# First feed-forward layer of a two-layer decoder: routed rows gathered per expert instead of dense experts

**Profiler page.** One profiled execution on the slowest core, in us unless ns is written; L12 is line 12 of the kernel. 1 busy time (PEld: TensorE's weight loads), 2 busy tenths in 40 slices (PEclk: granted clock), 3 DMA queues, 4 the chain that ended last, 5 costly groups with the idle time before them and its releaser, 6 DMA issues.

```text
span 967.7 us, 24161 instructions
## 1 busy us (share of the span) xinstructions
PE 859.7 (89%) x8276; PEld 693.5 (72%) x8276; DVE 589.6 (61%) x1610; ACT 480.3 (50%) x948; POOL 214.3 (22%) x187
## 2 busy tenths in 40 slices
PE   5478999999999889999999857999999999879996
PEld 3256777777776569999999735676767676648896
DVE  5866777777877574534345546667777777564332
ACT  3244565656564664323233425555656565644553
POOL 3543222212222024242425235110101011000000
PEclk9699999999999989999999978899999999888999
DMA  7956798888876120202020298567787786100001
GB/s 208 214 153 138 156 175 161 168 171 164 163 150 142 47 64 7 69 1 69 0 99 1 88 230 223 115 128 160 142 153 147 146 156 126 28 1 1 18 17 34
DMA packets 133604, 107.19 MB, mean 111 GB/s; under 512 B 64934, under 2 KB 127030, under 8 KB 133534
## 3 DMA queue, kind: packets, MB, share of 16 engines
q1 hardware_dynamic: 130566, 102.77, 49.3%
q10 hardware_dynamic: 2976, 3.61, 1.3%
HBM read 76.82 MB, written 29.29 MB: 110 GB/s over the span
## 4 chain that ended last, share of the span: by engine, by line
PE 54%; DMA 18%; SPq 8%; DVE 7%; issue 6%; ACT 4%; POOL 2%; ACTq 0%; DVEq 0%; POOLq 0%
PE ps L1370 27%; DMA cT<-in_ctxT 11%; PE ps L1433 8%; DMA QS<-mp 4%; PE ps L1459 4%; PE ps L1492 3%; PE ps L1482 3%; SPq L330 3%; SPq L316 2%; PE ps L1478 2%; DMA scr_q<-qp 1%; PE ps L1381 1%; DVE mx L1121 1%; PE ps L1409 1%; PE ps L1516 1%
## 5 line engine op out<-in xcount | busy, mean ns | idle before, releaser
L753 ACT ACTIVATE prob<-ps 128x400 f32<-128x400 f32 (+1 forms) x384 | 183.1, 499 | 76.9 <-PE ps L1482 70.3
L1459 PE MATMUL ps<-KS,QS 96*100 96x361 bf16 x512 | 167.0, 342 | 25.3 <-DMA QS<-scr_q 11.1
L1117 DVE CUSTOM_DVE_ANT_0 ps<-ps,biasq 100x361 f32<-100x361 f32 x256 | 135.1, 544 | 57.8 <-PE ps L1459 52.9
L1121 DVE TENSOR_REDUCE mx<-ps 100x1 f32<-100x361 f32 x256 | 127.6, 529 | 68.2 <-PE ps L1459 66.8
L1482 PEld LDWEIGHTS ps<-QS,KS 98*128 98x128 bf16 x1536 | 108.8, 100 | 43.8 <-issue 9.9
L1482 PE MATMUL ps<-QS,KS 98*128 98x100 bf16 x1536 | 133.7, 210 | 2.7 <-ACT prob L753 2.7
L1433 PE MATMUL ps<-cT,wk 128*128 128x361 f32 x256 | 104.8, 521 | 30.7 <-DMA cT<-in_ctxT 21.4
L1459 PEld LDWEIGHTS ps<-KS,QS 96*100 96x100 bf16 x512 | 64.7, 128 | 60.8 <-issue 19.8
L549 POOL TENSOR_TENSOR kp<-kr,kp 128x722 bf16<-128x722 f32 x32 | 47.6, 1487 | 233.5 <-ACT kp L724 233.5
L1433 PEld LDWEIGHTS ps<-cT,wk 128*128 128x128 f32 x256 | 48.9, 209 | 54.6 <-issue 25.0
L1274 DVE TENSOR_TENSOR hlo<-hh,hhi 128x400 fp32r<-128x400 f32 x88 | 51.2, 583 | 58.2 <-ACT hhi L961 53.7
(11 more groups left out here) (161 smaller groups left out, 1787.6 us busy)
## 6 DMA issues: line engine op xcount, KB each, us to landing
scr_k<-kp SPq DMA_DIRECT2D x96, 180.5 KB, 5.0
KS<-scr_k SPq DMA_DIRECT2D x64, 270.8 KB, 3.7
cT<-in_ctxT SPq DMA_DIRECT2D x32, 361.0 KB, 4.9
KS<-scr_k SPq DMA_DIRECT2D x64, 180.5 KB, 4.0
scr_q<-qp SPq DMA_DIRECT2D x48, 200.0 KB, 3.1
QS<-scr_q SPq DMA_DIRECT2D x64, 150.0 KB, 4.1
wbc<-scr_w SPq DMA_DIRECT2D x16, 400.0 KB
KS<-scr_k SPq DMA_DIRECT2D x64, 90.2 KB, 4.2
```

Source lines behind the costliest of these rows:

```text
L753: nc.scalar.activation(prob[0:KROWS[t], t, hg, :], ps[0:KROWS[t], c % 2, 0:HQ * S], ACT.Exp).then_inc(a["exp"], 1)
L1117: nc.vector.tensor_tensor_reduce(ps[0:S, banks[h % len(banks)], 0:S2], ps[0:S, banks[h % len(banks)], 0:S2], biasq[p][:, :], 1.0, -3.0e38, ...
L1121: nc.vector.reduce_max(mx[:, h:h + 1], ps[0:S, banks[h % len(banks)], 0:S2], axis=AX.X).then_inc(a["max"], 1)
L1459: mm(ps[0:S, banks[h % len(banks)], 0:S2], QS[p][0:SROWS, h, :], KS[p][0:SROWS, h * S2:(h + 1) * S2], start=True, stop=True).then_inc(a["s ...
```

**Old kernel.**

| what | value |
| --- | --- |
| median of 3 runs | 964.24 us (961.29 to 964.9) |
| the profiled execution, its own time | 969.46 us |
| its span | 967.7 us |
| PE busy | 859.7 us (89%), 8276 matmuls |
| PEld busy | 693.5 us (72%) |
| VectorE busy | 589.6 us (61%) |
| ScalarE busy | 480.3 us (50%) |
| GpSimd busy | 214.3 us (22%) |
| mean granted TensorE clock | 0.956 of full speed |
| chain that ended last | PE 54%, DMA 18%, SPq 8%, DVE 7%, issue 6%, ACT 4%, POOL 2% |

**Reference program.**

```python
logits = x @ W_gate_router                      # x: layer norm of the residual, [1600, 256], 8 experts
scores = jax.nn.sigmoid(logits)
_, sel = jax.lax.top_k(scores + expert_bias, 2)
top_scores = jnp.take_along_axis(scores, sel, axis=1)
top_scores = top_scores / (top_scores.sum(-1, keepdims=True) + EPS)
shared = jax.nn.silu(x @ Wg_s) * (x @ Wu_s) @ Wd_s          # 256 -> 192 -> 256
h = jax.nn.silu(jnp.einsum('nd,edf->enf', xr, Wg)) * jnp.einsum('nd,edf->enf', xr, Wu)
out_all = jnp.einsum('enf,efd->end', h, Wd)                 # F = 192
routed = out_all[exp, jnp.arange(exp.shape[0])] * w[:, None]
out = shared.at[tok].add(routed)
```

**Change tried.** Feed-forward 0 takes each row only through the shared expert and its two own. TensorE counts, for every row and expert, how many earlier rows chose it (a triangular matmul), and VectorE turns the counts into addresses and into a table of 32 tiles of 128 rows (25 if all were full, and 7 for rounding up). GpSimd scatters the normalised rows to lists in DRAM with 32 indirect DMAs; a tile is loaded from a row address in a register, turned on TensorE, and multiplied with the weights of the expert that a second register names. Now the rows stand still and the weights move: 6 matmuls of 384 columns up, 6 of 256 columns down, and 4 transposes for a tile. The shared expert is 16 more such items of 100 rows, without the row transposes: 12 run before the routed tiles and 4 after. Results go to DRAM, GpSimd gathers them with 32 indirect DMAs, VectorE adds them with their weights, and only then come the statistics, norms and queries of attention 1. Weights are split in 14 pieces, six of their low parts on GpSimd during attention 0, eight pieces during the first eight items.

```diff
+TM = P
+NT = B * S * 2 // TM + E - 1
+REGION = B * S + TM
+NSH = 12
+NI = B + NT
+FH = F // 2
...
+        scr_x = dram("scr_x", [E * REGION, D], F32)
+        scr_y = dram("scr_y", [NT * TM, D], F32)
...
+        def shared(n):
+            return n < NSH or n >= NSH + NT
...
+            def rows_load(i):
+                if i >= 3:
+                    sp.wait_ge(s0["xT"], START + i - 2)
+                r = nc.values_load(x_row[0:1, i:i + 1], engines=(mybir.EngineType.SP,), min_val=0, max_val=E * REGION - TM,
+                                   skip_runtime_bounds_check_because=COUNTED_ROWS)
+                sp.dma_start(xg[i % 3][:, :], scr_x[bass.ds(r, TM)]).then_inc(s_xg[i % 3], 16)
+
+            def rows_store(i):
+                sp.wait_ge(s0["y_copied"], START + i + 1)
+                sp.dma_start(scr_y[i * TM:(i + 1) * TM], yt[i % 2][:, :]).then_inc(s_yst[i % 2], 16)
...
+            sp.wait_ge(s0["tab"], START + NTAB)
+            sp.wait_ge(s_scat, 16 * 2 * B)
+            sp.wait_ge(s_zero, 16 * (1 + E))
+            for i in range(6):
+                rows_load(i)
+            for i in range(NT):
+                if i + 6 < NT:
+                    rows_load(i + 6)
+                rows_store(i)
...
+            def gather(b):
+                p = b % SLOTS
+                if b >= SLOTS:
+                    pool.wait_ge(s0["x"], START + B + 2 * (b - SLOTS + 1))
+                for j in range(2):
+                    nc.gpsimd.indirect_dma_start(yg[:, p, j, :], None, scr_y,
+                                                 bass.IndirectOffsetOnAxis(yposi[:, j, b:b + 1], 0)).then_inc(s_gat[p], 16)
...
+                    gather(0)
                     k3(l, 1)
-                    norm(Q1, GE)
-                    split_q(1)
-                    k3(l, 2)
-                    split_q(2)
-                    split_q(3)
+                    for g in range(NG):
+                        for b in range(g * GB, (g + 1) * GB):
+                            if b > 0:
+                                gather(b)
+                            if b == 2 * GB + SLOTS - 1:
+                                k3(l, 2)
+                        norm(Q1, g)
...
-            def scale_hidden(g, last):
-
-                for i in range(2, NFT0):
-                    pool.wait_ge(s0["gu"], START + NFT0 * g + i + 1)
-                    pool.wait_ge(s0["y"], START + NFT0 * g + i - 1)
-                    e = (i - 2) * P // F
-                    pool.wait_ge(s_wbc[e // 2], 16 + 16 * (g + 1))
-                    own = scaled(NFT0 - 1) * g + scaled(i - 1)
-                    if i > 2:
-                        pool.wait_ge(s0["h"], START + own)
-                    if ((i - 2) * P + P - 1) // F == e:
-                        nc.gpsimd.tensor_tensor(hh[i % 2][:, :], gu[i % 2][:, :], wbc[:, e, :], ALU.mult).then_inc(s0["h"], 1)
...
+            def scatter(b):
+                pool.wait_ge(sn["xn"], START + B * F0 + b + 1)
+                for j in range(2):
+                    nc.gpsimd.indirect_dma_start(scr_x, bass.IndirectOffsetOnAxis(posi[:, j, b:b + 1], 0),
+                                                 xn4[:, b, :], None).then_inc(s_scat, 16)
+
+            for part in range(2):
+                pool.wait_ge(s0["rt"], START + NRT * part + 11)
+                for b in range(PARTS[part][0] * GB, PARTS[part][1] * GB):
+                    scatter(b)
...
+                    act.wait_ge(s_scat, 16 * 2 * B)
...
+            def token_high(n):
+
+                act.wait_ge(s0["up"], START + max(n - 1, 0))
+                act.wait_ge(s0["xl"], START + max(n - 1, 0))
+                if shared(n):
+                    b = batch_of(n)
+                    act.wait_ge(sn["xT"], START + NG * F0 + b // GB + 1)
+                    nc.scalar.activation(xTh[n % 2][:, :, 0:S], xT[:, :, b * S:(b + 1) * S], ACT.Copy).then_inc(s0["xh"], 1)
                 else:
-                    act.wait_ge(s0["h"], START + scaled(NFT0 - 1) * g + scaled(i))
-                nc.scalar.activation(hhi[i % 2][0:rows, :], hh[i % 2][0:rows, :], ACT.Copy).then_inc(s0["hi"], 1)
-
-            def group0(g, first, last):
-                for i in range(NFT0):
...
+            def rows_out(n):
+
+                i = slot_tile(n)
+                act.wait_ge(s0["y"], START + n + 1)
+                act.wait_ge(s_yst[i % 2], 16 * (i // 2))
+                nc.scalar.activation(yt[i % 2][:, :], ps[:, 4 + n % 2, 0:D], ACT.Copy).then_inc(s0["y_copied"], 1)
...
+            def positions(part):
+
+                r = s0["rt"]
+                b0, b1 = (g * GB for g in PARTS[part])
+                bs, sh, base = slice(b0, b1), [S, b1 - b0, E], NRT * part
+                dve.wait_ge(s0["cnt"], START + 2 * part + 1)
+                nc.vector.tensor_tensor(place[:, bs, :], ps[0:S, 7 - part, 0:(b1 - b0) * E].rearrange("s (b e) -> s b e", e=E),
+                                        bc(regions[:, :].unsqueeze(1), sh), ALU.add).then_inc(r, 1)
                 dve.wait_ge(r, START + base + 8)
-                nc.vector.reduce_sum(wsum[:, bs], wsel[:, bs, :], axis=AX.X).then_inc(r, 1)
+                nc.vector.tensor_tensor(bsc[:, bs, :], oh[:, 0, bs, :], place[:, bs, :], ALU.mult)
+                nc.vector.tensor_tensor(mx8[:, bs, :], oh[:, 1, bs, :], place[:, bs, :], ALU.mult).then_inc(r, 1)
                 dve.wait_ge(r, START + base + 9)
-                nc.vector.tensor_scalar(wsum[:, bs], wsum[:, bs], ROUTE_EPS, None, ALU.add).then_inc(r, 1)
+                nc.vector.reduce_sum(pf[:, 0, bs], bsc[:, bs, :], axis=AX.X)
+                nc.vector.reduce_sum(pf[:, 1, bs], mx8[:, bs, :], axis=AX.X).then_inc(r, 1)
...
+                nc.vector.scalar_tensor_tensor(x_row[:, :], ei[:, :], float(E), row[:, :], ALU.is_lt, ALU.mult).then_inc(t, 1)
...
+            def combine(g):
+
+                dve.wait_ge(s0["rt"], START + 2 * NRT + NROWS + 10)
+                for b in range(g * GB, (g + 1) * GB):
+                    p = b % SLOTS
+                    dve.wait_ge(s_gat[p], 32 * (b // SLOTS + 1))
+                    for j in range(2):
+                        dve.wait_ge(s0["x"], START + B + 2 * b + j)
+                        nc.vector.scalar_tensor_tensor(x_sb[:, b, :], yg[:, p, j, :], wj[:, j, b:b + 1], x_sb[:, b, :],
+                                                       ALU.mult, ALU.add).then_inc(s0["x"], 1)
+                    stats(Q1, b, s0["x"], B + 2 * b + 2)
...
+            def items(a, b):
+                token_low(a)
+                token_low(a + 1)
+                if a == 0:
+                    dve.wait_ge(s_const, NCONST)
+                    route(0)
+                for n in range(a - 1, b + 1):
+                    if n + 1 < b:
+                        gate_up(n + 1)
+                    if a <= n < b:
+                        act_low(n)
+                    if n + 3 < b:
+                        token_low(n + 3)
+                    if n - 1 >= a and shared(n - 1):
+                        add_shared(n - 1)
+                    if n == AT_NORM - 1:
+                        norm(F0, GE)
+                    if n == AT_PLACES:
+                        positions(0)
+                    if 0 <= n < NPIECES - NPOOL:
+                        low_piece(NPOOL + n)
+                    if n == AT_TURN:
+                        route(1)
+                    if n == AT_TOTALS:
+                        positions(1)
+                        tile_table()
+                    if n == NSH + 2:
+                        result_rows()
+                        shares(0)
+                        shares(1)
+                    if n == NI - 3:
+                        wv_low(1)
+
+            items(0, NSH)
+            items(NSH, NI)
 
             def residual(s, l, g):
...
+            def expert_of(n):
+
+                i = slot_tile(n)
+                return nc.values_load(expert[0:1, i:i + 1], engines=(mybir.EngineType.PE,), min_val=0, max_val=E - 1,
+                                      skip_runtime_bounds_check_because="the table holds at most E - 1")
+
+            def turn_rows(n):
+
+                i = slot_tile(n)
+                pe.wait_ge(s_xg[i % 3], 16 * (i // 3 + 2))
+                pe.wait_ge(s0["xl"], START + max(n - 1, 0))
                 for k in range(KT):
-                    x = split_mm(ps[:, i % 2, 0:GT], (Wgh[:, k, cols], Wgl[:, k, cols]), (xh[:, k, :], xl[:, k, :]),
-                                 k == 0, k == KT - 1)
-                x.then_inc(s0["g"], 1)
-                pe.wait_ge(s0["gu"], START + NFT0 * g + max(i - 1, 0))
+                    x = nc.tensor.transpose(ps[:, 6 + n % 2, k * TM:(k + 1) * TM], xg[i % 3][:, k * P:(k + 1) * P], ident[:, :])
+                x.then_inc(s0["xT"], 1)
+
+            def up(n, e):
+                rows = rows_of(n)
+                pe.wait_ge(s0["xl"], START + n + 1)
+                pe.wait_ge(s0["h"], START + max(n - 1, 0))
```

(186 more changed lines are left out.)

584 lines of the change are left out of this document (322 added, 262 removed).

**Predicted.** The prediction took TensorE to bound feed-forward 0, with a chain of scatters and gathers entering. Its sum was 964 - 51 (stage) + 22 (attention 1 starting later) + 5 (lower clock) = 940 us, range 905 to 990.

**After the run.** Slower: a run takes 3.0% more time than it did.

The changed kernel takes 993.4 us in the median of ten runs (985.95 to 997.8), the kernel before 963.75 us (958.83 to 969.32). The ratio is 1.0303, with a 95% interval of 1.0265 to 1.0341: 3% slower, where 940 us had been forecast. The span of the profiled execution is 995.0 us, against 967.7 us before.

A forecast was written before the change was run, and what follows sets the result against it.

The forecast's parts named there:

- What the stage saves: Feed-forward 0, bound by TensorE: the stage shrinks from 203 to about 152 us, saving 51 us.
- A routed tile: Feed-forward 0 on TensorE: one routed tile costs about 2.3 us with its transposes.
- The first routed tile: Feed-forward 0: after routing, 32 scatters, landing and loading, it starts 55 to 65 us into the stage.
- Reading the expert's number into a register: Routed tiles of feed-forward 0: register reads may hold TensorE up, so the 32 tiles take 75 to 93 us.
- the 32 routed tiles: Feed-forward 0 on TensorE: together they take 75 to 93 us.
- the last 4 shared items: End of feed-forward 0: they take 8 us of TensorE after the routed tiles.
- The first 12 shared items: Start of feed-forward 0: some 24 us of TensorE work, or 35 us with VectorE's weight pieces and routing.
- The price of an indirect DMA: GpSimd's scatters and gathers: each between 1.07 us and half as much again, 34 to 51 us for 32.
- The strongest way to a slower kernel: Indirect DMA at 2.5 us of GpSimd, scatter and gather 80 us each: 1010 us; slower by any way 0.21.
- What attention 1 gets behind the stage: Start of attention 1: gathers, norms, splits, query store and load in line, 80 to 105 us; 22 us given back likeliest.
- The clock: TensorE after idle stretches: a lower clock costs a few us more, 5 us in the sum.

**Why the prediction was wrong.**

The prediction was 940 us, and the cause of the measured 993.4 us is one term: what attention 1 has to do after the stage (feed-forward 0), before its loop can begin. It was put at 22 us more than before, 27 us with what a lower clock was to cost, and was 79 us more.

**What the stage saves: right in the total.** The forecast was that fewer and narrower matmuls, less a hole while the scatters finish, shorten the stage from 203 to about 152 us; it took 151.95 us. A routed tile was put at 2.3 us and takes 2.20 us (the tile at 444.00 us is followed by the next at 446.20 us), with TensorE without a gap from 430 to 480 us. The first routed tile was put 55 to 65 us into the stage and its first matmul came at 408.42 us, 66 us into it and just above that, after TensorE had waited 19.1 us for the first scattered rows. Reading the expert's number into a register, feared as a stall, doesn't show. The total came out so closely because errors nearly cancel: against the middle of each forecast range, the first routed tile came 6 us late, the 32 routed tiles took 74.7 us from the first one's first matmul to the next shared item's, where 84 us was the middle and 75 us the lower end, and the last 4 shared items took 10.8 us instead of 8. The first 12 shared items took 45 us, not 24 to 35, which cost nothing, as the last scatter was issued later still, 59 us into the stage.

**The price of an indirect DMA: right.** It was put between 1.07 us and half as much again of GpSimd. The trace has 1.01 us for a gather and a gap of 0.30 us, 1.31 us from one to the next, 42 us for 32; the 32 scatters took 45 us from the first to the last, some of them up to 2.0 us long. The strongest way to a slower kernel had been a price of 2.5 us; the kernel is slower, but not for that reason. The Trainium skill, in "DMA: Bandwidth & Descriptors", section "Anatomy of one DMA — SWDGE (gpsimd) path", gives a DMA issued by GpSimd about 2.0 us fixed plus its bytes over 436 GB/s; the estimate from it for 100 rows of 1 KB is 2.2 us. The trace does not agree: the median for a gather here, from issue to landing, was 3.0 us.

**What attention 1 gets behind the stage: wrong, and this is the step that failed.** The forecast put 32 gathers (34 to 51 us), norms, splits, a query store and a load into one line of 80 to 105 us, in place of the 72 us that lay between the stage and a landed query load before, 22 us more as the likeliest. That sum leaves 46 to 54 us for everything but the gathers, less than the 72 us that had stood there without any gather, and with three more groups of rows to norm. Measured between the end of the stage and the load of score maxima in the loop's first step, the start went from 62.4 to 141.7 us; the query load that the forecast went by moved by the same 79 us. Taking the work out in steps divides the 79.3 us:

| what the kernel keeps at the start of attention 1 | start, us |
| --- | --- |
| everything | 141.7 |
| without the 32 gathers | 106.9 |
| without gathers, adds, statistics, norms and transposes | 76.9 |
| the kernel before the change | 62.4 |

The first step, 35 us, is the gathers in line. The second, 30 us, is work for which the forecast's sum had no room: the dense kernel norms three of its four groups of rows while TensorE is still busy with the last group of the stage, while the changed kernel gathers only when all routed tiles are stored, so that all four groups are normed behind the stage (at 528.95, 559.59, 590.72 and 607.20 us, the stage ending at 493.95 us). Up to 6 us of these 30 go with TensorE's clock: the query projections took 18.3 us in the kernel without the gathers and 12.5 us in the one without the norms too. GpSimd's norm step in the kernel before, whose stage ends at 549.14 us:

```profile
512.46 1.04 POOL L528 TENSOR_TENSOR rstd<-var_eps,neg_half 100x4 f32<-100x4 f32 x1
517.92 1.02 POOL L528 TENSOR_TENSOR rstd<-var_eps,neg_half 100x4 f32<-100x4 f32 x1
525.18 1.04 POOL L528 TENSOR_TENSOR rstd<-var_eps,neg_half 100x4 f32<-100x4 f32 x1
...
567.97 1.02 POOL L528 TENSOR_TENSOR rstd<-var_eps,neg_half 100x4 f32<-100x4 f32 x1
```

The last 14.5 us fit the new order of keys, values and queries: with gathers and norms left out, the first query projection still starts 18.3 us behind the stage, and 4.3 us behind it in the kernel before. No run changed that order alone. The steps depend on the order in which the work is taken out, and they hold the waits in the queues too, which the next paragraph is about.

The forecast also counted as one line of issues what is a round trip, walked once per group of rows: gather, add, norm, transpose, project, split, and only then the next gather, because GpSimd takes its queue in order and the split of a group's queries (which waited 10.7 us, until the transposes, the projection and ScalarE's copy of that group were done) stood ahead of the next group's gathers. The norms of the first two groups lie at 528.95 and 559.59 us, 30.6 us apart. With six gather buffers in place of two and the gathers moved ahead of the splits, and all arithmetic unchanged, the ratio to the kernel before fell from 1.0303 to 1.0093 and the start from 141.7 to 122.1 us. Either alone did little: with GpSimd's order changed alone the ratio was 1.0237, with six buffers alone 1.0309. So about two thirds of the measured loss over the kernel before is queue order together with too few buffers, and goes away without leaving out any work.

**The clock: the sign right, the size partly open.** "A few us" had been added for a lower clock after idle stretches. In this start TensorE was granted 0.66 of full speed on average, in that of the kernel before 0.81; eight query projections took 5.3 us, against 2.95 us in a kernel where filling matmuls had kept TensorE busy up to that point, and eight transposes 1.58 against 0.85 us. Three groups are projected at the half clock and four transposed, which makes an estimate of 3 x 2.4 + 4 x 0.7 = 10 us for projections and transposes, an upper bound for these two, as one group's transposes have other work beside them. The Trainium skill, "TensorE: Matmul & The Clock Gate", part 1, section "What's actually happening", has the array's clock follow how busy it has been, with 1.2 GHz for a cold array; the granted 0.5 from 386 to 406 us, when TensorE was almost idle, agrees. That these 10 us could be won was not shown: matmuls that nobody reads, put into the gaps until some 2.7 us before the rows came, left the projections at or near the half clock and the ratio at 1.027, with an interval of 1.0234 to 1.0306.

**The sum.** Before the stage 4 us less, the stage 51 us less, the start 79 us more, the loop and the rest 3 us more: 27.3 us, the difference of the two spans. The forecast had -51, +22 and +5, a change of -24 us; the start accounts for 52 us of the difference, 79 us where 27 had been put.

**What to carry to other kernels.**

When a change turns a stage's results from arriving group by group into arriving all at the end, list what the next stage used to do under the cover of this one, and charge all of it; here that, the gathers and the waits between them took 79 us where the stage saved 51. Count a scatter or gather not by its issue time alone but by the round trip of each group, and look at what stands between two of them in the issuing engine's queue. In this kernel more buffers and an earlier place in the queue were worth little alone and 20 us together.

**What the runs showed of the hardware.**

- A matmul whose moving operand is addressed by a register has the pace of a static one: starts 0.17 us apart for 384 columns and 0.12 us for 256, and one register read of the expert per tile leaves no gap.
- Filling the gaps almost to the end doesn't keep the clock: after the filling and a pause of 2.7 us the stretch in which the transposes begin still reads a granted clock of 1.00; a second pause of 0.9 us follows the transposes, and the next 4 us read 0.61, with eight projections at 5.70 us. Where the filling lasted until the rows came, so that only the 0.9 us were left, they took 2.95 us.
- An fp32 matmul of 512 columns takes 0.86 us at the full clock, in two passes of 0.43 us.
